# Setup of the second attention: keys normalized from the rsqrt on, Wq centred behind them, y of four tiles fetched in the setup

**Trace summary.** How to read it: one execution, slowest core, us unless ns; L and a number is a source line. 1 busy time by engine, 2 the same in 40 slices (tenths; PEclk the granted TensorE clock), 3 DMA queues, 4 the chain that set the end, 5 groups by cost and what they waited for, 6 DMA issues and landing times. The chain is left out here.

```text
span 1442.6 us, 24286 instructions
## 1 busy us (share of the span) xinstructions
PE 1225.5 (85%) x7069; PEld 984.1 (68%) x7070; DVE 883.6 (61%) x1720; ACT 701.8 (49%) x1519; POOL 576.2 (40%) x577
## 2 busy tenths in 40 slices
PE   5788898247999999989379999999999359999996
PEld 3234354226787878845268888888888249999996
DVE  4775744785555555534268878778875366666663
ACT  2423332014555555533246666666665216655562
POOL 2251100111222222130657888888877443323321
PEclk9998998657999999997689999999999659999999
DMA  5400000511222222230101111111111444333300
GB/s 166 122 1 30 0 29 30 175 44 42 67 65 65 65 65 65 58 103 1 33 19 36 53 56 56 56 56 56 56 41 45 157 141 156 120 109 115 112 14 7
DMA packets 75593, 96.98 MB, mean 67 GB/s; under 512 B 17883, under 2 KB 62555, under 8 KB 75263
## 3 DMA queue, kind: packets, MB, share of 16 engines
q1 hardware_dynamic: 63039, 63.63, 13.5%
q0 software_dynamic: 11648, 32.14, 7.5%
q10 hardware_dynamic: 832, 0.26, 0.1%
HBM read 65.66 MB, written 31.46 MB: 67 GB/s over the span
## 5 line engine op out<-in xcount | busy, mean ns | idle before, releaser
L1184 POOL DMA_INDIRECT a_space<-xn_scratch,r_token x72 | 69.8, 970 | 256.6 <-PE e_x_ps L1200 219.6
L1702 POOL TENSOR_TENSOR a1m_rstd<-a1m_var,a1m_power 128x18 f32<-128x18 f32 x39 | 126.6, 3247 | 70.8 <-DVE a1m_var L2005 70.8
L1804 PE MATMUL a_y_ps<-arena,a1m_eT 128*128 128x256 f32 x640 | 145.0, 382 | 0.0
L1270 ACT ACTIVATE e_h_relu<-e_hT_ps,e_b_now 128x128 f32<-128x128 f32 x288 | 82.1, 368 | 124.7 <-PE e_hT_ps L1228 120.1
L1304 DVE COPY e_h<-e_h_ps 128x512 f32<-128x512 f32 x72 | 49.8, 692 | 139.1 <-PE e_h_ps L1194 135.8
L1804 PEld LDWEIGHTS a_y_ps<-arena,a1m_eT 128*128 128x128 f32 x640 | 120.3, 192 | 15.3
L1690 POOL TENSOR_TENSOR a1m_e_n<-a1m_e,a1m_rsum 128x616 f32<-128x616 f32 (+2 forms) x96 | 108.7, 1159 | 0.2 <-issue 0.2
L2223 POOL DMA_INDIRECT out_dram<-e_y,e_target x40 | 42.9, 1073 | 160.1 <-DVE e_y L2401 160.1
L2245 PE MATMUL e_y_ps<-e_w_hi,e_hT_hi 128*128 128x256 f32 x320 | 91.9, 287 | 12.8 <-DVE e_hT_lo L2382 12.8
L530 ACT ACTIVATE a0m_e<-a_scores_ps,a0m_nmx 128x1024 f32<-128x1024 f32 x40 | 44.6, 1115 | 113.0 <-DVE a0m_nmx L606 113.0
L2382 DVE TENSOR_TENSOR e_hT_lo<-e_h,e_hT_hi 128x320 fp32r<-128x320 f32 x128 | 62.6, 495 | 46.1 <-ACT e_hT_hi L2313 46.1
(11 more groups left out here) (302 smaller groups left out, 3488.2 us busy)
## 6 DMA issues: line engine op xcount, KB each, us to landing
x_sb<-in_L_ffn_w_dram SPq DMA_DIRECT2D x16, 1024.0 KB, 6.6
y_scratch<-a_space SPq DMA_DIRECT2D x72, 128.0 KB, 1.7
arena<-in_L_ffn_W_dram SPq DMA_DIRECT2D x2, 2048.0 KB, 10.5
xn_scratch<-a0m_xn SPq DMA_DIRECT2D x4, 1024.0 KB, 4.5
e_w<-in_L_ffn_W_dram SPq DMA_DIRECT2D x4, 1024.0 KB, 9.1
xm_scratch<-a1m_xn SPq DMA_DIRECT2D x32, 128.0 KB, 1.7
xm_scratch<-x_sb SPq DMA_DIRECT2D x32, 128.0 KB
out_dram<-x_sb SPq DMA_DIRECT2D x32, 128.0 KB
```

The lines of the kernel that those rows point to most:

```text
L1184: pool.indirect_dma_start(xg[:, b, :], None, xn_dram, bass.IndirectOffsetOnAxis(ap=r.token[:, t:t + 1], axis=0)).then_inc(gathered[b], 16)
L1270: act.activation(h_relu[:, at], hT_ps[:, b, at], ACT.Relu, bias=b1_now[:, b, j:j + 1]).then_inc(relu_ready, 1)
L1702: pool.tensor_tensor(rstd[:, b, :], var[:, b, :], power[:], ALU.pow).then_inc(rstd_ready, 1)
L1804: last = pe.matmul(y_ps[:, t % 2, 0:D], eT[:, j, :], vwo[:, n, j, :], start=(j == 0), stop=(j == JT - 1))
```

**Starting point.**

| what | value |
|---|---|
| time, median of 3 runs | 1447.7 us (1446.84 to 1452.31) |
| profiled execution, its own time | 1444.28 us |
| its span in the trace | 1442.6 us |
| mean granted TensorE clock, share of full | 0.915 |
| TensorE matmul busy | 1225.5 us (85%) |
| VectorE busy | 883.6 us (61%) |
| ScalarE busy | 701.8 us (49%) |
| GpSimd busy | 576.2 us (40%) |

**Computes.**

```python
def _L1_xattn_ref(hidden_states, encoder_hidden_states, Wq, Wk, Wv, Wo, bo, q_gamma, q_beta, k_gamma, k_beta):
    # H, NH, HD = 256, 16, 64
    q = (hidden_states @ Wq).reshape(B, N, NH, HD).transpose(0, 2, 1, 3)
    k = (encoder_hidden_states @ Wk).reshape(B, M, NH, HD).transpose(0, 2, 1, 3)
    v = (encoder_hidden_states @ Wv).reshape(B, M, NH, HD).transpose(0, 2, 1, 3)
    q = layernorm(q, q_gamma, q_beta)
    k = layernorm(k, k_gamma, k_beta)
    attn = softmax(einsum('bhnd,bhmd->bhnm', q, k) * HD ** -0.5)
    out = einsum('bhnm,bhmd->bhnd', attn, v)
    return out.transpose(0, 2, 1, 3).reshape(B, N, INNER) @ Wo + bo

x = x + L0_xattn(layernorm(x), ctx)      # first attention
x = x + L0_ffn(layernorm(x))             # 8 experts, top 2: y below is its experts' output
x = x + _L1_xattn_ref(layernorm(x), ctx, ...)
x = x + L1_ffn(layernorm(x))             # 8 experts, top 1 with a capacity
```

**Modification.** The buffer `yg` and its semaphores move out of the main loop's scope, and the setup's GpSimd issues the gathers of the first four tiles behind its memsets; the main loop gathers from the fifth tile on. On VectorE, `centre` of Wq moves from before the keys' normalization to behind it. On TensorE, spreads 0 and 1 come ahead of the last two value products, and the later spreads follow Wo stages 0 to 5 instead of 1 to 6. On ScalarE, the cast of Wq moves from before the first Wo copy to before the thirteenth of twenty.

```diff
--- before.py
+++ after.py
@@ -1393,6 +1393,17 @@
         gq2, betaq2 = sb("gq2", [P, 1]), sb("betaq2", [P, 1])
         b_in = sem("b_in")
         setup_chain, dve_chain = sem("setup_chain"), sem("dve_chain")
+        YR = 4
+        yg = sb("yg", [P, YR, K0, D])
+        gathered = [sem(f"gathered{b}") for b in range(YR)]
+
+        def gather_y(pool, n, t):
+
+            i = TB * n + t
+            for j in range(K0):
+                pool.indirect_dma_start(yg[:, t % YR, j, :], None, y0_dram,
+                                        bass.IndirectOffsetOnAxis(ap=r0.slot[j][:, i:i + 1], axis=0)
+                                        ).then_inc(gathered[t % YR], 16)
 
         with ExitStack() as c2:
             def sb2(name, shape, dt=F32):
@@ -1460,6 +1471,8 @@
                                    pattern=[[-1, G * P]], channel_multiplier=HD).then_inc(consts_ready, 1)
                 pool.memset(v_pairs[:], 0.0).then_inc(consts_ready, 1)
                 pool.memset(k_pairs[:], 0.0).then_inc(consts_ready, 1)
+                for t in range(YR):
+                    gather_y(pool, 0, t)
 
             @block.tensor
             def _(pe):
@@ -1506,8 +1519,8 @@
                                     last = pe.matmul(o_ps[32 * q:32 * q + 32, i % 2, at], v_pairs[:, n, g, P:WIDE],
                                                      wo[:, g, :], start=True, stop=True)
                         last.then_inc(vwo_done, 1)
-                        if 1 <= i < G - 1:
-                            spread_rstd(i + 1)
+                        if i < G - 2:
+                            spread_rstd(i + 2)
 
                 def spread_rstd(g):
                     if g >= 2:
@@ -1520,15 +1533,17 @@
                         square_sums(g - 1)
                 of_values(0)
                 square_sums(G - 1)
-                for g in range(1, G):
+                for g in range(1, G - 2):
+                    of_values(g)
+                pe.wait_ge(rstd_ready, 1)
+                spread_rstd(0)
+                spread_rstd(1)
+                for g in range(G - 2, G):
                     of_values(g)
                 pe.wait_ge(b_in, 16 * 9)
                 for k in range(KC):
                     last = pe.transpose(gate_ps[:, k * E:(k + 1) * E], gate_rows[:, k * P:(k + 1) * P], ident[0:E, 0:E])
                 last.then_inc(vwo_done, 1)
-                pe.wait_ge(rstd_ready, 1)
-                spread_rstd(0)
-                spread_rstd(1)
                 pe.wait_ge(v_placed, PAIR * G)
                 pe.wait_ge(a1.wk_in, 48)
                 for n in range(NB):
@@ -1550,10 +1565,11 @@
                                  ).then_inc(v_placed, 1)
                 act.wait_ge(vwo_done, 1)
                 act.copy(gate_sb[:, :, :].rearrange("p k e -> p (k e)"), gate_ps[:, 0:KC * E])
-                act.wait_ge(wq_centred, 1)
-                act.copy(wq_hi[:], wq[:]).then_inc(wq_hi_ready, 1)
                 for i in range(BANKS * NB):
                     n, b = divmod(i, BANKS)
+                    if i == BANKS * 5 // 2:
+                        act.wait_ge(wq_centred, 1)
+                        act.copy(wq_hi[:], wq[:]).then_inc(wq_hi_ready, 1)
                     act.wait_ge(vwo_done, i + 2)
                     act.copy(vwo[:, n, 2 * b:2 * b + 2, :].rearrange("p j d -> p (j d)"), o_ps[:, i % 2, :]
                              ).then_inc(vwo_taken, 1)
@@ -1569,9 +1585,6 @@
                 link(dve.tensor_scalar(var[:], var_ps[0:HEADS, 0:NS], 1.0 / HD, EPS, ALU.mult, ALU.add))
                 rsqrt(dve, chain, rstd[:], var[:], tmp[:])
                 dve.sem_inc(rstd_ready, 1)
-                dve.wait_ge(a1.wk_in, 48)
-                centre(dve, chain, wq, means, HD)
-                dve.sem_inc(wq_centred, 1)
                 dve.wait_ge(k_taken, G)
                 dve.wait_ge(b_in, 16 * 9)
                 dve.wait_ge(consts_ready, HEADS_READY + 2)
@@ -1587,6 +1600,9 @@
                         dve.tensor_scalar(k_pairs[at, :, g, h * S:(h + 1) * S],
                                           k_n[at, g % 2, :].rearrange("p (n s) -> p n s", s=S),
                                           gk2[at, 0:1], betak2[at, 0:1], ALU.mult, ALU.add).then_inc(k_placed, 1)
+                dve.wait_ge(a1.wk_in, 48)
+                centre(dve, chain, wq, means, HD)
+                dve.sem_inc(wq_centred, 1)
                 dve.wait_ge(wq_hi_ready, 1)
                 dve.tensor_tensor(wq_lo[:], wq[:], wq_hi[:].bitcast(F32), ALU.subtract)
 
@@ -1597,8 +1613,6 @@
             def sem3(name):
                 return c2.enter_context(nc.semaphore("a1m_" + name))
 
-            YR = 4
-            yg = sb3("yg", [P, YR, K0, D])
             VN = 2 + HEADS
             stats, moment = sb3("stats", [P, 2, 6]), sb3("moment", [P, 2, 2, VN])
             var, rstd, power = sb3("var", [P, 2, VN]), sb3("rstd", [P, 2, VN]), sb3("power", [P, VN])
@@ -1624,7 +1638,6 @@
             var_ready, rstd_ready, mean_scaled, shift_ready, root_consts = (
                 sem3(s) for s in ("var_ready", "rstd_ready", "mean_scaled", "shift_ready", "root_consts"))
             x_added, x_out, sq_ready, e_pads = (sem3(s) for s in ("x_added", "x_out", "sq_ready", "e_pads"))
-            gathered = [sem3(f"gathered{b}") for b in range(YR)]
             xn2_out = [sem3(f"xn2_out{b}") for b in range(2)]
 
             ORDER = [("qT", 0, 2, 0), ("qT", 1, 2, 1), ("eT", 0, 0, 3), ("eT", 1, 0, 0), ("q", 0, 4, 2),
@@ -1707,16 +1720,11 @@
                     pool.tensor_tensor(shift[:, b, :], zeros[:], mean_r[:, b, :], ALU.subtract).then_inc(shift_ready, 1)
 
                 def slot(n, k):
-                    if has(n, k + AHEAD):
-                        t = k + AHEAD
-                        i = TB * n + t
-
+                    t = k + AHEAD
+                    if has(n, t) and TB * n + t >= YR:
                         wait(pool, combined, n, t - YR)
                         alone(pool, passed)
-                        for j in range(K0):
-                            pool.indirect_dma_start(yg[:, t % YR, j, :], None, y0_dram,
-                                                    bass.IndirectOffsetOnAxis(ap=r0.slot[j][:, i:i + 1], axis=0)
-                                                    ).then_inc(gathered[t % YR], 16)
+                        gather_y(pool, n, t)
                     if has(n, k - 1):
                         t = k - 1
                         wait(pool, y_taken, n, t)
```

**Estimate beforehand.** It took the second attention's setup to bound the kernel; 7.5 us saved there and the 4.13 us wait for the first gather of y sum to about 11.5 us, giving 1436.2 us, range 1431 to 1443.5.

**After the run.** The edit saved 1.2% of the run time.

| | median | lowest to highest | runs |
|---|---|---|---|
| before | 1448.6 us | 1446.84 to 1452.31 | 4 |
| after | 1431.55 us | 1429.75 to 1435.88 | 4 |
| after, measured again | 1429.29 us | 1427.48 to 1435.77 | 12 |
| before, beside these | 1441.7 us | 1431.58 to 1448.91 | 17 |

The first comparison gives 17 us, ratio 0.9883 with a 95% interval of 0.9853 to 0.9913. The second, with more runs, gives 12.4 us, ratio 0.9932 (0.9905 to 0.9959). The profiled execution of after took 1435.88 us, the slowest of its four, with a span of 1434.2 us.

The account below looks back on a forecast made before the run.

Parts of the forecast that it names:

- What bounded the setup: Second attention's setup: cast of Wq, waiting for centring, delays Wo copies; TensorE runs dry, stages take 2.08 us, not 1.0.
- The stall during the cast: Setup, late Wo stages: the cast's stall may cost the clock for a while, so 7.5 us is taken instead of 9.
- The 9 us without the fall: Setup: if the clock stays up, the last eight Wo stages end near 677 us instead of 685.96, saving 9 us.
- The gathers: Main loop's start: VectorE's 4.13 us wait for the first gather of y goes, with the gather issued under the setup.
- The other side: Wo stages: clock falls at 651 us all the same, last stages end near 697, time 1455 us; chance of slower 0.05.

Follow-up runs that it names:

- the filler: Five surplus TensorE products that nobody reads, added to the kernel before after Wo stage 1 and the spread behind it; 1433.41 us, ratio 0.9941.

**Why the prediction was right, and where its terms were off.**

The change made the kernel faster mainly because TensorE keeps its upper clock level through the Wo stages of the second attention's setup: the granted clock there is 1.00 instead of 0.50 for some 20 us, the first ten of the twenty stages (the groups of products that take the values through Wo) take 14.4 us instead of 25.3, and the setup is 8.3 us shorter, of 12.4 us in all. The other 4.1 us are the wait for the first gather of expert outputs, which now runs under the setup.

- **What bounded the setup.** The prediction said that ScalarE's cast of Wq, waiting for VectorE's centring, holds up the first Wo copies, that TensorE then runs dry, and that its stages afterwards run at the lower clock level. This held. Before, TensorE waited 0.28 us ahead of the spread behind the second Wo stage (a spread is the product that brings the keys' reciprocal root to all partitions) and 0.90 us ahead of the third stage; the granted clock fell from 1.00 to 0.50 at about 655 us, and it stayed there for some 20 us; a stage with its spread took 3.3 us instead of 1.77. With five surplus products put into just those waits, and the old order kept, the clock stayed at 1.00 and the setup took 55.2 us instead of 64.0, although the third stage began even later (4.90 us behind the first instead of 3.95). So the price was not the waits of about 1.2 us: of the 10.8 us by which the first ten stages were longer, the rest, about 9.7 us (10.84 less 0.28 and 0.90, an estimate), is the clock's.
- **Which move earned it.** The prediction counted the whole new order as one. Moving the cast alone, with centring still ahead of the keys, gave a setup of 54.4 us, against 55.8 us with keys, centring, spreads and cast all moved and the gathers left where they were. The keys ahead of the centring bought nothing more here. The first Wo stage even comes 1.1 us later (0.8 us was forecast, for the two spreads that go ahead of the last value products): the spreads are the same work as before, but they no longer fill the time in which ScalarE copies out the last values, and TensorE waits 0.72 us for these copies ahead of the stage at 657.19 us.
- **The stall during the cast.** The prediction took 1.5 us off a gain of 9 us, in case the clock falls when the cast stops the copies in the thirteenth stage. That step failed. TensorE did wait there, 1.24 us ahead of the stage at 676.68 us (it was busy for 1.44 of 2 us from 674 to 676), but the clock remained 1.00, and the last ten stages took 1.3 us longer than before, about the wait alone. The setup's gain was 8.3 us instead of the 7.5 us forecast. The 9 us without the fall were not quite reached either: six stages with a spread took 10.57 us instead of the 9.84 us of the working (six of 1.0 + 0.64 us). So the 7.5 us came near in part because two errors stood against each other.
- **The gathers.** Forecast 4 us, measured 4.1: the first sum of y comes 0.91 us after the loop's start instead of 5.00. With the gathers alone moved, the setup remained at 64.0 us, so they cost it nothing.
- **The sum and the time.** Forecast 11.5 us, measured 12.4 us in the comparison with more runs (1441.7 to 1429.29 us). In parts, the new order with the gathers left in the main loop took 0.9938 of the time of the kernel before, and the old order with the gathers moved 0.9976; multiplied, 0.9914 against 0.9932 for the whole. The first comparison's 17 us rests on four runs each, and its four runs of before lie higher (1448.6 us) than 17 and 35 later ones (1441.7 and 1442.08 us). The forecast time of 1436.2 us starts from such a high median too (1447.7 us of three runs), and its range ended below at 1431 us: the first result of 1431.55 us lies just inside, the later 1429.29 us outside. The difference is what the prediction had right; that the first result fell inside its range was in part luck with the level. In seven profiled executions the code ahead of the setup, the same in all, ended anywhere from 619.7 to 629.2 us, so that a few runs are easily some us off. The granted clock of that first part varies too (in the first 130 us 0.88 in the execution that ended it at 629.2 us and 0.93 in the one at 619.7 us, from 300 to 400 us 0.77 and 0.84); whether that accounts for the spread was not shown.
- **The other side.** The prediction's way to a slower time was a clock that falls at the start of the Wo stages all the same. It didn't fall: spread, stage and copy follow each other there without the cast between them, and the window from 656 to 660 us shows 1.00 with TensorE busy 3.28 of 4 us.

**What to carry to other kernels.**

Look at the granted clock stretch by stretch wherever a stage of TensorE suddenly takes twice as long: the wait ahead of the fall may be small, and the stretch at the lower level many times as dear (here waits of 1.2 us, and about 9.7 us for the clock). A large operation that some later stage needs doesn't belong in the queue of the engine that frees TensorE's banks, ahead of the first of them; moving the cast alone gave a setup of 54.4 us instead of 64.0, and the whole new order 55.8 us. A gather whose indices and source are ready long before can be issued in the idle GpSimd of the stage before (here idle for 51.89 us), if its buffer lives there too; it took away a wait of 4.1 us and left the setup at 64.0 us.

**What the runs showed of the hardware.**

In the kernel before, the clock's fall at the Wo stages was cheap to cause and dear in its effect: waits of 0.28 and 0.90 us, 1.2 us in all, cost about 20 us at a granted clock of 0.50, during which TensorE counted as busy in every window from 656 us on. Both profiled executions that have these two waits show the fall, the kernel before and the same with the gathers moved (0.64 in the window from 652 to 654 us, 0.50 in every window from 654 to 672 us), and in both the clock fell once in these stages and came back once. Before, it came back at about 675 us (0.59 in the window from 674 to 676 us, 1.00 behind it), after the last spread, which began at 668.97 us; whether the stages without a spread brought it back was not tested. A low clock did not always last that long: at the start of the same setup it was 0.61 and 0.54 in the windows from 624 to 628 us and 1.00 behind them, and in after, from 628 to 634 us, 0.88, 0.50 and 0.76. The same mix of stages and spreads kept 1.00 in all five profiled executions in which the clock had not fallen among them, and neither a wait of 0.72 us ahead of the first Wo stage (657.19 us of after) nor one of 1.24 us behind the later cast (676.68 us of after) lowered it. Why the two waits of the kernel before cost the level and these did not was not settled; that filling those two keeps it, was shown (1.00 in every window from 648 to 676 us with the filler).
